# Moving the LayerNorm's normalising step from VectorE to GpSimd in a fused attention and feed-forward kernel

**Trace summary.** One profiled execution on the slowest core, in us unless ns is written; L12 is line 12 of the kernel. 1 busy time (PEld: TensorE's weight loads), 2 busy tenths in 40 slices (PEclk: granted clock), 3 DMA queues, 4 the chain that ended last, 5 costly groups with the idle time before them and its releaser, 6 DMA issues.

```text
span 333.9 us, 14761 instructions
## 1 busy us (share of the span) xinstructions
PE 272.4 (82%) x6274; PEld 186.9 (56%) x6274; DVE 255.9 (77%) x683; ACT 218.1 (65%) x457; POOL 102.0 (31%) x220
## 2 busy tenths in 40 slices
PE   3229899889998989999888689999999689877432
PEld 1103367566665657797656366797776366544221
DVE  5218999999987887877797977878789986463773
ACT  3004398669787876867686756867667685795453
POOL 6837836005433942452150100453110100100100
PEclk9999799999999999999999979999999999999755
DMA  4625895600621473043307100043300000000000
GB/s 131 162 74 163 172 283 175 116 4 20 168 76 36 145 148 99 5 124 72 102 2 177 17 2 21 4 140 56 99 4 3 3 2 20 4 2 3 2 16 18
DMA packets 20375, 23.98 MB, mean 72 GB/s; under 512 B 2358, under 2 KB 17622, under 8 KB 19542
## 3 DMA queue, kind: packets, MB, share of 16 engines
q1 hardware_dynamic: 19484, 22.31, 25.9%
q10 hardware_dynamic: 826, 0.72, 0.8%
HBM read 13.44 MB, written 9.37 MB: 68 GB/s over the span
## 4 chain that ended last, share of the span: by engine, by line
PE 57%; DVE 17%; issue 7%; ACT 6%; POOL 5%; DMA 5%; ACTq 1%; SPq 0%; DVEq 0%; POOLq 0%
PE st L874 18%; PE pv L928 14%; PE sm L874 11%; PE side L874 10%; DVE masked L708 4%; DMA qst<-q_scratch 3%; DVE row_max L705 2%; ACT probs L580 2%; PE side L1017 2%; DVE y L836 1%; ACTq L356 1%; ACT o_raw L587 1%; DMA q_scratch<-q_parts 1%; DMA ctx_sb<-ctxT 1%; DVE y L843 1%
## 5 line engine op out<-in xcount | busy, mean ns | idle before, releaser
L580 ACT ACTIVATE probs<-st 128x512 f32<-128x512 f32 x256 | 149.0, 595 | 50.7 <-PE st L874 48.6
L874 PE MATMUL sm<-kst,qst 128*32 128x512 bf16 x1024 | 113.5, 392 | 19.6 <-DMA qst<-q_scratch 13.3
L874 PE MATMUL st<-qst,kst 128*32 128x256 bf16 x2048 | 113.0, 275 | 0.8 <-ACT probs L580 0.8
L708 DVE CUSTOM_DVE_ANT_0 masked<-sm,mask_max 128x512 bf16<-128x512 f32 x128 | 85.5, 686 | 21.0 <-PE sm L874 19.9
L705 DVE TENSOR_REDUCE row_max<-sm 128x1 f32<-128x512 f32 x128 | 82.2, 684 | 23.4 <-PE sm L874 21.8
L874 PEld LDWEIGHTS st<-qst,kst 128*32 128x32 bf16 x2048 | 69.7, 97 | 31.8 <-ACT probs L580 4.1
L928 PE MATMUL pv<-probs,vst 128*32 128x256 f32 x1024 | 84.1, 384 | 2.5 <-ACT o_raw L587 2.0
L874 PE MATMUL st<-mask_exp,id 128*32 128x512 bf16 x512 | 56.8, 380 | 1.8 <-ACT probs L580 1.8
L874 PEld LDWEIGHTS sm<-kst,qst 128*32 128x32 bf16 x1024 | 37.9, 98 | 28.3 <-DMA qst<-q_scratch 14.1
L928 PEld LDWEIGHTS pv<-probs,vst 128*32 128x32 f32 x1024 | 35.1, 110 | 13.9 <-ACT o_raw L587 6.6
L547 POOL CAST max_parts<-row_max 128x8 bf16<-128x8 f32 x32 | 6.5, 202 | 106.5 <-DVE row_max L708 81.9
(11 more groups left out here) (121 smaller groups left out, 344.7 us busy)
## 6 DMA issues: line engine op xcount, KB each, us to landing
kst<-k_scratch SPq DMA_DIRECT2D x14, 384.0 KB, 5.9
k_scratch<-k_parts SPq DMA_DIRECT2D x7, 384.0 KB, 2.9
qst<-q_scratch SPq DMA_DIRECT2D x14, 192.0 KB, 6.2
k_scratch<-k_parts SPq DMA_DIRECT2D x7, 256.0 KB, 2.9
q_scratch<-q_parts SPq DMA_DIRECT2D x7, 192.0 KB
k_scratch<-k_parts SPq DMA_DIRECT2D x10, 128.0 KB, 3.0
q_scratch<-q_parts SPq DMA_DIRECT2D x7, 128.0 KB
ctx_sb<-ctxT SPq DMA_DIRECT2D x2, 256.0 KB, 3.0
```

Source lines behind the costliest of these rows:

```text
L580: nc.scalar.activation(probs[step % NP][:, 2 * odd:2 * odd + 2, :], st[half % NST][:, :, :], ACT.Exp, scale=SCALES[layer]).then_inc(exp_do ...
L708: nc.vector.tensor_tensor_reduce(masked[:, n % 2, :], sm[count % NSM][:, :], mask_max[:, n // HG, :], 1.0, MASK_EXP, ALU.add, ALU.max, m_o ...
L874: ins = nc.tensor.matmul(out[c:c + 32], lhsT[:, c:c + 32], rhs, start=start, stop=stop)
```

**Timings so far.**

| what | value |
| --- | --- |
| time, median of 3 (lowest, highest) | 335.72 us (332.91, 339.03) |
| profiled execution, its own time | 335.67 us |
| its span in the profile | 333.9 us |
| TensorE matmul busy | 272.4 us, 82% |
| VectorE busy | 255.9 us, 77% |
| ScalarE busy | 218.1 us, 65% |
| GpSimd busy | 102.0 us, 31% |
| chain that ended last | TensorE 57%, VectorE 17%, issue 7%, ScalarE 6%, GpSimd 5%, DMA 5% |

**Computes.**

```python
def _layernorm(x, axis=-1, eps=1e-05):
    m = jnp.mean(x, axis=axis, keepdims=True)
    v = jnp.var(x, axis=axis, keepdims=True)
    return (x - m) / jnp.sqrt(v + eps)
...
    x = x + _L0_xattn_ref(ctx_1024, ctx_1024, _layernorm(x, axis=-1), ...)
    x = x + _L0_ffn_ref(_layernorm(x, axis=-1), ...)
    x = x + _L1_xattn_ref(_layernorm(x, axis=-1), ctx_1024, ctx_1024, mask, ...)
    x = x + _L1_ffn_ref(_layernorm(x, axis=-1), ...)
    return x
```

**Modification.** The loop of the `norm` task moves into a function that both engines can call. VectorE calls it for three LayerNorms (those ahead of the attention in the first two blocks, and the one behind it in the last block), GpSimd for the other 17. On GpSimd the gain and the shift of the first feed-forward follow behind it, as before. The statistics and the reciprocal root stay where they were.

```diff
--- before.py
+++ after.py
@@ -161,6 +161,7 @@
         "hid_t", "hq_t", "down", "max_t", "weight_mean")
 JOB = {task: n for n, task in enumerate(t for t in ORDER if t[0] in JOBS)}
 
+DVE_NORMS = (("norm", 0, 0), ("norm", 1, 0), ("norm", NB - 1, 1))
 NTH = {}
 for _task in ORDER:
     NTH[_task] = sum(1 for t in NTH if t[0] == _task[0])
@@ -334,6 +335,24 @@
 
         def q_split_aps():
             return q_f[:, :], q_rest[:, :], [q_parts[:, i, :] for i in range(3)]
+
+        def normalise(eng, unit, task):
+
+            kind, k, t = task
+            layer, b = BLOCKS[k]
+            dst, m = norm_target(k, t), NTH[task] % NM
+            src = z if (layer == 0 and t == 2) else res[:, b, :, :]
+            eng.wait_ge(rstd_done, NTH[task] + 1)
+            if t == 0:
+                before = [q for q in JOB if q[0] == "x_t" and BLOCKS[q[1]][0] == layer and NTH[q] < NTH[("x_t", k, 0)]]
+                if before:
+                    eng.wait_ge(filled, JOB[before[-1]] + 1)
+            if layer == 0 and t == 1 and b:
+                eng.wait_ge(ffn0_added, b)
+            for i in range(QT):
+                ins = unit.tensor_scalar(dst[:, i, :], src[:, i, :], moments[m][:, i, 0:1], rstd[m][:, i:i + 1],
+                                              ALU.subtract, ALU.mult)
+            ins.then_inc(norm_done, 1)
 
         def norm_target(k, t):
             layer, _ = BLOCKS[k]
@@ -551,7 +570,10 @@
                         pool.wait_ge(stats_done, NTH[task] + 1)
                         link(nc.gpsimd.tensor_scalar(var_eps[NTH[task] % NM][:, :], moments[NTH[task] % NM][:, :, 1], EPS, None, ALU.add))
                         nc.gpsimd.tensor_tensor(rstd[NTH[task] % NM][:, :], var_eps[NTH[task] % NM][:, :], neghalf[:, :], ALU.pow).then_inc(rstd_done, 1)
-                    elif kind == "norm" and t == 2:
+                    elif kind == "norm" and task not in DVE_NORMS:
+                        normalise(pool, nc.gpsimd, task)
+                        if t < 2:
+                            continue
                         layer, b = BLOCKS[k]
                         pool.wait_ge(norm_done, NTH[task] + 1)
                         gamma = rows_sb[:, GAMMA:GAMMA + 1, :].broadcast_to([128, QT, D])
@@ -728,21 +750,8 @@
                         for i in range(QT):
                             ins = nc.vector.bn_aggr(moments[m][:, i, :], bn[m][:, i, :])
                         ins.then_inc(stats_done, 1)
-                    elif kind == "norm":
-                        layer, b = BLOCKS[k]
-                        dst, m = norm_target(k, t), NTH[task] % NM
-                        src = z if (layer == 0 and t == 2) else res[:, b, :, :]
-                        dve.wait_ge(rstd_done, NTH[task] + 1)
-                        if t == 0:
-                            before = [q for q in JOB if q[0] == "x_t" and BLOCKS[q[1]][0] == layer and NTH[q] < NTH[("x_t", k, 0)]]
-                            if before:
-                                dve.wait_ge(filled, JOB[before[-1]] + 1)
-                        if layer == 0 and t == 1 and b:
-                            dve.wait_ge(ffn0_added, b)
-                        for i in range(QT):
-                            ins = nc.vector.tensor_scalar(dst[:, i, :], src[:, i, :], moments[m][:, i, 0:1], rstd[m][:, i:i + 1],
-                                                          ALU.subtract, ALU.mult)
-                        ins.then_inc(norm_done, 1)
+                    elif kind == "norm" and task in DVE_NORMS:
+                        normalise(dve, nc.vector, task)
                     elif kind == "out_t":
                         dve.wait_ge(filled, JOB[task] + 1)
                         if NTH[task] >= QT and t == 0:
```

**After the run.** The edit cost 6.1% of the run time.

The kernel after takes 356.79 us (median of 6 runs, 354.46 to 358.41), beside 336.46 us for the kernel before in the same session: a ratio of 1.0612, 95% interval 1.0563 to 1.0661. It is 6% slower, where no difference was forecast.

What follows compares the result with a forecast made beforehand. TensorE was taken to bound the middle of the kernel, with VectorE nearly full from 60 to 100 us. The sum was 335.7 - 3 (lighter VectorE) + 4 (two first-layer blocks), about 336.7 us, range 331 to 342.

Steps and rivals of the forecast that it cites:

- 4 us lost at two first-layer blocks: Query norms behind the first key split in GpSimd's list: 3 us charged at the block near 107 us, 1 us at the other.
- the GpSimd pair: Each of 17 normalising pairs moved to GpSimd: estimated 0.8 us a pair, 14 us in all, mostly in idle time.
- the remaining norms have slack: All moved norms outside the two charged first-layer blocks: claimed to have slack in the schedule, so nothing was charged.
- The stall that was foreseen: Near 107 us GpSimd normalises xq only after the first key split; TensorE's transpose waits until about 110.8, some 2.7 us.
- The gain that was credited: Some 10 us of work leaves VectorE; 3 us credited, counting its feeding of TensorE through three score buffers.
- The way to slower that was named: Second-norm chains 1 to 2 us late stall both engines at four blocks, pair 1.4 us: near 345 us; slower chance 0.15.

**Why the prediction was wrong.**

The prediction was 336.7 us, range 331 to 342, with no difference as the likeliest outcome; 356.79 us was measured beside 336.46, a ratio of 1.061. It summed 3 us gained from a lighter VectorE and 4 us lost at two first-layer blocks.

**The main cause.** The change put a 1.6 us pair of GpSimd operations in the place of a pair of VectorE that mostly took 0.6 us, into a list that GpSimd works in sequence and on whose results TensorE and VectorE wait in their own fixed order. With a 0.40 us copy in place of each pair, and all order, waits and hand-overs kept, the ratio fell from 1.061 to 1.012. That is about 16 of the 20 us. The copy is shorter than VectorE's pair was; for a pair as long as that (0.6 us), a straight line from 0.40 to 1.3 us gives a ratio of 1.020. By this estimate 14 us are the extra length, and some 7 us are left for the place in the list and the hand-over.

**The step that was mis-sized: the GpSimd pair.** It was estimated at 0.8 us, from the 0.40 us of a GpSimd cast and the 0.67 to 0.73 us of its 128x256 tensor operations. Two operations of 0.80 us each were measured, twice the estimate, so that GpSimd got 27.4 us of work instead of 14. With constants as scalars one operation took 0.65 us, and a single copy of 256 columns 0.396 us. The cast was the wrong row to lean on: not only the columns count. The kind of scalar made 0.15 us; that the second arithmetic step makes the rest is likely and was not shown. The Trainium skill, GPSIMD Engine Reference, section 4.1 "Engine selection", tells to keep elementwise work on VectorE and calls GpSimd's one-input operations roughly line-rate. The trace agrees with the advice; for this one-input operation it measured 802 ns against 342 ns on VectorE, and the measurement decides.

**The step that was false: "the remaining norms have slack".** Even at 0.8 us a pair the kernel would not have stayed within 1 us of the one before. Between the ratios measured at 0.40 us (1.012) and 1.3 us (1.046), a straight line gives 1.027 at 0.8 us, an estimate of some 9 us. The start of ScalarE's copy of each unit (four steps of the attention; there are 32) shows where the lag comes in. Beside the jumps of 2.7 and 5.4 us at the two blocks that were charged, where xq stands behind a key split, there are three more:

- 4.3 us at units 7 and 8 and 5.1 us at unit 11. They are the chain of the second norm (normalise, statistics, root, normalise, gain, shift, add), followed by statistics and one more norm, xq; all but the statistics are on GpSimd, with TensorE's transpose one step behind the last norm.
- 3.1 us from unit 14 to 18, of which 2.3 us at unit 17. That is mostly another norm, xf, the one behind the attention in the second layer. At 189.08 us it too stands behind a key split in GpSimd's list. VectorE waits 1.7 us for it, and TensorE 3.4 us for the tile `back_diag` that VectorE makes from it (2.1 us before). With z and xf alone on GpSimd this jump is there (2.4 us at unit 17), with xq alone only 0.7 us of it.

In the kernel before, TensorE already waited 0.78 us for the xq behind the second norm; that row was a sign that the slack was used up. After, VectorE waited 1.92 us for the add, and TensorE 1.93 us for xq. The first line is of the kernel before, the others are of the kernel after:

```profile
89.86 0.41 PE L966 MATMUL side<-id,xq 128*128 128x128 f32 x2 [0.78 <-DVE xq L743]
...
90.50 0.49 DVE L748 BATCH_NORM_STATS2 bn<-res 128x6 f32<-128x128 f32 x2 [1.92 <-POOL res L583]
...
94.23 0.66 PE L975 MATMUL side<-id,xq 128*128 128x128 f32 x2 [1.93 <-POOL xq L353]
```

Halving the change by kind shows both families: the six pairs ahead of the attention alone cost 3.4%, the eleven others alone 2.4%.

**The stall that was foreseen, and was larger.** The prediction read in the timeline that xq would stand behind the first key split at about 107 us, and charged 2.7 us for TensorE's wait (its own times, 107.99 and 110.8, give 2.8). TensorE waited 3.70 us there, at 117.38 us: the place was right, and the 0.8 us by which the pair was too short accounts for nearly all of the difference. Moving the query norm ahead of the split brought the ratio only from 1.061 to 1.047: the wait for xq fell by 5.1 us, and the wait for the row maxima that GpSimd splits, later in its list, rose by 2.6 us. So the order was real and the smaller part.

**The step that was missing: a stall can also lower TensorE's clock.** After the idle 4 us from 113.4 to 117.4 the granted clock was 0.70 for 1.6 us and 0.50 for the next 2 us (0.50 is 1.2 GHz, 1.00 is 2.4 GHz), and one score tile of four matmuls took 0.74 and 0.81 us in place of 0.40. The loss up to the next unit was 5.4 us for a wait of 3.70 us. Over the kernel TensorE's busy time rose by 4.3 us for the same 6274 matmuls. Of the 18.7 us between the two profiled spans, 14.4 are idle time of TensorE, and 4.3 are matmuls that took longer. It does not follow every stall: a wait of 2.59 us at 51.15 us left the clock at 1.00, and the same wait in the kernel with only the xq norms on GpSimd was followed by 2 us at 0.50. The Trainium skill, TensorE: Matmul & The Clock Gate, part 1, states that the gate has a full and a half rate, set by how busy the array has been; the 0.50 that followed the stall agrees.

**The gain that was credited: 3 us for VectorE.** VectorE did lose 10.1 us of work. About 1 us of it shows. In the kernel with the copy, which had the same relief, the lag behind the kernel before went from 0.1 to -0.6 us between units 1 and 8 and from 3.0 to 2.6 us between units 11 and 26, with eleven of the pairs inside. This is argued from traces and not isolated: the run meant to isolate it, with VectorE's pairs cut to 8 columns, left the operations at 285 to 347 ns and freed only 2.5 us of VectorE. It ran 0.7% (2.5 us) faster, with its lead in the trace there before the first of those pairs, so the credit is neither confirmed nor refuted.

**The way to slower that was named**, with a chance of 0.15 for all that is slower by over 2%, came closest: second-norm chains late by 1 to 2 us at four blocks and a longer pair. It was priced at 345 us with a pair of 1.4 us, and had neither the clock nor xf in it.

**What to carry to other kernels.**

An engine that is 31% busy can still have no free time at the places where others wait for it: before a link of a chain is moved to it, price the link by a row of the same operation, the same number of arithmetic steps and the same kind of scalars, and if there is none, take a bound from its dearest rows. Then go through every consumer of the chain, not only the two worst, and read how long it waits already; a wait of even 0.8 us says that there is no slack left at that place. A stall of TensorE of some microseconds can cost more than its length, since what follows may run at a lower granted clock.

**What the runs showed of the hardware.**

- GpSimd took 0.80 us for a subtract and multiply of 128x128 f32 with two per-partition scalars, 0.65 us with two constants, and 0.396 us for a plain copy of twice as many columns. VectorE took 0.34 us for the first where it ran undisturbed. In the kernel before, six of its 20 pairs, each beside a 128x256 operation of GpSimd, took 0.68 to 1.15 us instead of 0.57 to 0.61.
- On VectorE the same operation on 8 of the 128 columns still took 285 to 347 ns; cutting columns freed nearly nothing (2.5 us of VectorE's 255.9, for 34 operations).
- TensorE's granted clock was 0.50 after a stall of 3.70 us. After shorter ones it was 0.50 in some places (2.62 us with only the xq norms on GpSimd) and 1.00 in others (2.59 us in the kernel after). In the kernel with the copy it fell after a stall of 2.44 us, as its windows show:

```profile
108.00:110.00 2.00, 0.06 (x1) 0.09 (x2) 0.30 (x2) 0.00 (x0) 1.85 (x5) 0.89 0.00 0
110.00:112.00 2.00, 2.00 (x24) 1.48 (x28) 0.17 (x1) 1.28 (x3) 1.83 (x4) 0.50 0.00 0
```
